# The opening of a cross-attention kernel: slots that begin with four tiles of x, V's first tiles inside the slots

## What was changed

The slots begin at 0. The tiles 4 to 7 of x move to slots 0 to 3, with their loads in slots 0 and 1. V of the first eight context tiles is projected in slots -1 (ahead of the loop) to 6, where it was in 3 to 10; in slot 4 it stands ahead of Q's projection. The weight stream of the first group has a new order that begins with both tiles of Wv, Wq of head 0 and the first context tile; ScalarE issues these four loads, the sync engine the rest. The rope turns of the first four tiles come behind Q's first projection. VectorE's statistics, normalisations and low parts of the first four tiles are interleaved, as are GpSimd's gathers, inverses and low parts. The low parts of Wv move from VectorE to GpSimd.

```diff
--- before.py
+++ after.py
@@ -27,12 +27,12 @@
 MASKED = -3.0e38
-FIRST = -4
+FIRST = 0
 END = PAIRS + 13
...
-X_AT = {-2: 4, -1: 5, 0: 6, 1: 7} | {HALF - 5 + t: 8 + t for t in range(8)}
+X_AT = {t: 4 + t for t in range(4)} | {HALF - 5 + t: 8 + t for t in range(8)}
 ROPE_AT = {t: 4 + t for t in range(4)} | {HALF - 4 + t: 8 + t for t in range(8)}
@@ -43,8 +43,10 @@
+    if -1 <= n < 7:
+        return divmod(n + 1, 4)
     s, t = (n - 3) // 4, (n - 3) % 4
-    return (s, t) if 0 <= s < STEPS and (s // 2) % 2 == 0 else None
+    return (s, t) if 2 <= s < STEPS and (s // 2) % 2 == 0 else None
@@ -74,21 +76,18 @@
-    out = [(FIRST - 1, "q", 0, 0)]
+    out = [(-1, "v", 0, 0), (-1, "v", 1, 0), (-1, "q", 0, 0), (-1, "c", 0, 0), (-1, "c", 0, 1), (0, "c", 0, 2),
+           (0, "c", 0, 3), (0, "k", 0, 0), (0, "q", 0, 1), (1, "q", 0, 2), (1, "c", 1, 0), (2, "q", 0, 3),
+           (2, "c", 1, 1), (2, "c", 1, 2), (3, "c", 1, 3)]
     for G in range(HALVES * GROUPS):
-        for h in range(0 if G else 1, 3):
-            out.append((8 * G - 3 + h, "q", G, h))
-        out.append((8 * G - 2, "k", G, 0))
-        out.append((8 * G + (1 if G == 0 else 0), "q", G, 3))
-        if G % 2 == 0:
-            out.append((8 * G if G == 0 else 8 * G - 4, "v", G, 0))
-            out.append((8 * G + 2, "v", G + 1, 0))
+        if G:
+            out += [(8 * G - 3 + h, "q", G, h) for h in range(4)]
+            out.append((8 * G - 2, "k", G, 0))
+            if G % 2 == 0:
+                out += [(8 * G - 4, "v", G, 0), (8 * G + 2, "v", G + 1, 0)]
         out += [(8 * G + 3, "o", G, 0), (8 * G + 4, "o", G, 1), (8 * G + 8, "o", G, 2), (8 * G + 8, "o", G, 3)]
-    for half in range(HALVES):
-        s = 16 * half
-        for t in range(4):
-            out.append((HALF - 6 + t if half else (-2, -1, 0, 0)[t], "c", s, t))
-            out.append((HALF - 2 + t if half else t + 1, "c", s + 1, t))
+    for t in range(4):
+        out += [(HALF - 6 + t, "c", 16, t), (HALF - 2 + t, "c", 17, t)]
     return sorted(out, key=lambda w: w[0])
@@ -102,7 +101,7 @@
     _, kind, a, _ = STREAM[i]
-    return kind == "c" and a < 2 or kind == "v" and a < 2
+    return kind == "c" and a < 2
@@ -112,8 +111,10 @@
-    out = [("x", T) for T in range(4)]
+    out = [("x", T) for T in range(4)] + [("v", 0)]
     for n in range(FIRST, END):
+        if n == 4:
+            out.append(("v", v_count(*v_tile(n)) - 1))
         if 0 <= n < PAIRS:
@@ -124,7 +125,7 @@
             out.append(("k", n // 4))
-        if v_tile(n):
+        if v_tile(n) and n != 4:
             out.append(("v", v_count(*v_tile(n)) - 1))
@@ -323,6 +324,8 @@
                 for i in streamed(n):
+                    if i < 4:
+                        continue
                     _, kind, a, b = STREAM[i]
@@ -346,11 +349,11 @@
             sp.dma_start(idx.bitcast(I32), pos).then_inc(d_pos, 16)
-            sp.dma_start(acc[:, 0, :], x[0]).then_inc(d_x[0], 16)
-            sp.dma_start(ident[:, :], eye).then_inc(d_eye, 16)
-            for j in range(1, 4):
+            for j in range(4):
                 sp.dma_start(acc[:, j, :], x[j]).then_inc(d_x[j], 16)
-            load_stream(FIRST - 1)
+                if j == 1:
+                    sp.dma_start(ident[:, :], eye).then_inc(d_eye, 16)
+            load_stream(-1)
             for n in range(FIRST, END):
@@ -381,8 +384,8 @@
                     sp.dma_start(bias[:, :], fbias).then_inc(d_bias, 16)
-                if n == FIRST:
-                    for j in range(4, 8):
+                if n in (0, 1):
+                    for j in (2 * n + 4, 2 * n + 5):
                         sp.dma_start(acc[:, j, :], x[j]).then_inc(d_x[j], 16)
@@ -541,12 +544,16 @@
                 turn_x(T)
-            for T in range(4):
-                turn_rope(T)
+            project_v(0, 0)
             for n in range(FIRST, END):
                 m = n - 5
+                if n == 4:
+                    project_v(*v_tile(n))
                 if 0 <= n < PAIRS:
                     project_q(n)
+                if n == 0:
+                    for T in range(4):
+                        turn_rope(T)
                 if 0 <= m < PAIRS:
@@ -624,12 +631,13 @@
+            for i in range(4):
+                _, _, raw, src, loaded, _ = weight(*STREAM[i][1:])
+                act.dma_start(raw, src).then_inc(loaded, 16)
+            high(-1)
             for T in range(4):
                 x_high(T)
-                if T == 0:
-                    high(FIRST - 1)
-            for T in range(4):
-                rope(T)
+
             def exchange(i):
@@ -659,6 +667,9 @@
                 high(n)
+                if n == 0:
+                    for T in range(4):
+                        rope(T)
@@ -727,6 +738,11 @@
                                   XH[:, :, c].bitcast(F32), ALU.subtract).then_inc(v_xl, 1)
+
+            def low(i):
+                hi, lo, raw, _, _, _ = weight(*STREAM[i][1:])
+                dve.wait_ge(a_hi, i + 1)
+                dve.tensor_tensor(lo, raw, hi.bitcast(F32), ALU.subtract).then_inc(v_lo, 1)
@@ -806,12 +822,20 @@
             dve.tensor_copy(idx.bitcast(U32), pw).then_inc(v_idx, 1)
-            for T in range(4):
-                statistics("x", T)
-            for T in range(4):
-                normalise("x", T)
-            for T in range(4):
-                x_low(T)
+            statistics("x", 0)
+            statistics("x", 1)
+            normalise("x", 0)
+            statistics("x", 2)
+            statistics("x", 3)
+            normalise("x", 1)
+            normalise("x", 2)
+            x_low(0)
+            normalise("x", 3)
+            x_low(1)
+            low(3)
+            x_low(2)
+            x_low(3)
+            low(4)
             for n in range(FIRST, END):
@@ -844,9 +868,7 @@
                     if lo_on_dve(i):
-                        hi, lo, raw, _, _, _ = weight(*STREAM[i][1:])
-                        dve.wait_ge(a_hi, i + 1)
-                        dve.tensor_tensor(lo, raw, hi.bitcast(F32), ALU.subtract).then_inc(v_lo, 1)
+                        low(i)
@@ -933,12 +955,10 @@
-            def low(n):
-                for i in streamed(n):
-                    if not lo_on_dve(i):
-                        hi, lo, raw, _, _, _ = weight(*STREAM[i][1:])
-                        pool.wait_ge(a_hi, i + 1)
-                        pool.tensor_tensor(lo, raw, hi.bitcast(F32), ALU.subtract).then_inc(g_lo, 1)
+            def low(i):
+                hi, lo, raw, _, _, _ = weight(*STREAM[i][1:])
+                pool.wait_ge(a_hi, i + 1)
+                pool.tensor_tensor(lo, raw, hi.bitcast(F32), ALU.subtract).then_inc(g_lo, 1)
@@ -974,10 +994,17 @@
-            for T in range(4):
+            gather(0)
+            low(0)
+            inverse("x", 0)
+            low(1)
+            inverse("x", 1)
+            inverse("x", 2)
+            gather(1)
+            low(2)
+            inverse("x", 3)
+            for T in range(2, 5):
                 gather(T)
-                inverse("x", T)
-            low(FIRST - 1)
             for n in range(FIRST, END):
@@ -988,11 +1015,13 @@
                     rotate_q(n - 1)
-                low(n)
+                for i in streamed(n):
+                    if not lo_on_dve(i):
+                        low(i)
                 if n in FFN_AT and not is_last(n):
                     add_bias(FFN_AT[n])
-                if n < 0:
-                    gather(n + 8)
+                if n < 3:
+                    gather(n + 5)
                 if n == HALF - 7:
```

## What the kernel has to compute

```python
# x, ctx (32, 64, 512); Wq, Wo for 32 heads of 128, Wk, Wv for 8 heads; all float32
x = x + xattn(layernorm(x), ctx, pos, mask)
x = x + layernorm(x) @ mxfp4(kernel) + bias
# xattn: q = x@Wq, k = ctx@Wk, v = ctx@Wv, rope on q and k (cos/sin gathered by pos),
#        softmax(q k^T / sqrt(128), masked) @ v, @ Wo
```

## The kernel as it stood

| | |
|---|---|
| median of 3 runs | 1202.66 us (1199.63 to 1207.07) |
| the profiled execution | 1200.87 us, span 1198.6 us, granted clock 0.991 |
| TensorE (PE) busy | 1146.0 us, 96% |
| VectorE (DVE) busy | 799.7 us, 67% |
| ScalarE (ACT) busy | 739.5 us, 62% |
| GpSimd (POOL) busy | 635.4 us, 53% |
| DMA, mean over the span | 53 GB/s; the first of 40 slices 223 GB/s |

### One profiled run, no edit

The page is one execution under the profiler, slowest core; times in us unless marked ns, Lnnn a source line. Parts: engine busy times, 40 slices in busy tenths (PEclk is TensorE's granted clock), DMA queues, the critical chain, the costliest instruction groups (busy, mean ns, idle before and its releaser), DMA issues.

```text
span 1198.6 us, 19666 instructions
## 1 busy us (share of the span) xinstructions
PE 1146.0 (96%) x6308; PEld 972.7 (81%) x6320; DVE 799.7 (67%) x1738; ACT 739.5 (62%) x2297; POOL 635.4 (53%) x522
## 2 busy tenths in 40 slices
PE   3999999899999999999999999999999999999987
PEld 3788788787887788888788888888888888888764
DVE  6677677656767566668778765656566565656576
ACT  3585666656666466667766456766666666765551
POOL 6765544446554454559756455464655455454423
PEclk8999999999999899999999999999999999999999
DMA  7221200102010120123312221010201111010001
GB/s 223 80 65 32 79 15 31 59 31 71 15 65 24 37 65 19 45 89 106 99 51 71 80 80 54 27 54 18 76 5 36 45 43 55 27 54 1 19 9 62
DMA packets 51603, 63.47 MB, mean 53 GB/s; under 512 B 8752, under 2 KB 27312, under 8 KB 51504
## 3 DMA queue, kind: packets, MB, share of 16 engines
q1 hardware_dynamic: 50736, 60.12, 16.1%
q0 software_dynamic: 768, 2.10, 0.6%
HBM read 58.01 MB, written 4.19 MB: 52 GB/s over the span
## 4 chain that ended last, share of the span: by engine, by line
PE 71%; POOL 10%; issue 8%; DVE 5%; ACT 4%; DMA 2%; SPq 0%; ACTq 0%; POOLq 0%; DVEq 0%
PE proj L400 12%; PE proj L401 12%; PE proj L402 12%; PE pS L491 7%; PE pO L400 7%; PE pO L401 7%; PE pO L402 6%; POOL qT L969 2%; POOL t L964 2%; PE pV L518 2%; PE pV L519 2%; PE pT L501 2%; POOL OL L941 2%; ACT pS L678 1%; POOL QL L941 1%
## 5 line engine op out<-in xcount | busy, mean ns | idle before, releaser
L964 POOL TENSOR_TENSOR t<-t,SIN 128x512 f32<-128x512 f32 x128 | 165.0, 1289 | 274.2 <-ACT t L642 274.1
L668 ACT CAST PS<-pT 64x256 fp32r<-64x256 f32 x256 | 94.1, 367 | 330.9 <-PE pV L519 327.6
L400 PE MATMUL proj<-XH,QH 128*128 128x512 f32 x512 | 201.8, 394 | 0.6 <-ACT t L642 0.6
L401 PE MATMUL proj<-XL,QH 128*128 128x512 f32 x512 | 199.9, 390 | 0.0
L402 PE MATMUL proj<-XH,QL 128*128 128x512 f32 x512 | 199.7, 390 | 0.0
L400 PE MATMUL pO<-OH,AH 128*128 128x512 f32 x448 | 180.0, 402 | 0.0
L401 PE MATMUL pO<-OL,AH 128*128 128x512 f32 x448 | 176.7, 394 | 0.0
L402 PE MATMUL pO<-OH,AL 128*128 128x512 f32 x448 | 176.0, 393 | 0.0
L969 POOL TENSOR_TENSOR qT<-qT,t 128x512 f32<-128x512 f32 x128 | 165.6, 1294 | 10.0
L678 ACT ACTIVATE pS<-pS,tiny 128x64 f32<-128x64 f32 x512 | 146.6, 286 | 9.6 <-DVE tiny L874 6.6
L491 PEld LDWEIGHTS pS<-kT,qT 128*128 128x128 f32 x1024 | 131.8, 191 | 24.0 <-issue 14.7
(11 more groups left out here) (130 smaller groups left out, 2604.8 us busy)
## 6 DMA issues: line engine op xcount, KB each, us to landing
QR<-wq SPq DMA_DIRECT2D x64, 256.0 KB, 2.8
OR<-wo SPq DMA_DIRECT2D x64, 256.0 KB, 3.0
acc<-x SPq DMA_DIRECT2D x16, 256.0 KB, 3.3
KR<-wk SPq DMA_DIRECT2D x16, 256.0 KB
CR<-ctxT SPq DMA_DIRECT2D x16, 256.0 KB, 4.2
UR<-wv SPq DMA_DIRECT2D x16, 256.0 KB, 3.5
out<-acc SPq DMA_DIRECT2D x16, 256.0 KB, 2.0
rawx<-x SPq DMA_DIRECT2D x8, 256.0 KB, 2.7
```

The costliest lines, as they stand in the source:

```text
L400: pe.matmul(dst, lh, rh, start=k == 0, stop=False)
L401: pe.matmul(dst, lh, rl, start=False, stop=False)
L668: act.copy(PS[ROWS[i], i, :], pT[ROWS[i], 0:256]).then_inc(a_ph, 1)
L964: pool.tensor_tensor(t2[:, :], t2[:, :], SIN[:, 512 * (s % 2):512 * (s % 2) + 512], ALU.mult).then_inc(g_qs, 1)
```

## On the chip

The edit hardly moved the run time (-0.34%).

Over 20 runs each the changed kernel takes 1198.7 us (1196.91 to 1201.98) and the kernel before 1203.03 us (1198.83 to 1207.31): a ratio of 0.9966, 95% interval 0.9954 to 0.9977. The profiled execution of the changed kernel took 1198.02 us, with a span of 1196.2 us and a granted clock of 0.995; that of the kernel before was one of its quicker ones, so the two traces differ by 2.4 us only. In single executions of either kernel the mean granted clock varies (0.988 to 0.995 over the 20 of the changed kernel), and the time with it, so a difference of 1 or 2 us between two traces may be one of executions.

What follows compares the result with a forecast made beforehand. The prediction took TensorE to bound the kernel once dense work has begun, with the change acting ahead of that. It summed 1202.7 - 8 (earlier start) + 1.5 (new waits) to about 1196 us, range 1189 to 1202 us.

Steps and rivals of the forecast that it cites:

- Dense work begins earlier: Ahead of slot 0: V's, then Q's first projection begin at 15 to 17 us, 9 to 11 us earlier; 7 to 9 us left.
- Weights as a second wait ahead of that projection: Before Q's first projection: weights issued behind eight tiles of x are a wait the change removes; no separate size given.
- New waits of 1 to 2 us: Slots 1 to 4: TensorE and GpSimd each have about 5 us of work, so 1 to 2 us return as waits.
- the V tiles as moved and neutral: V projections, ahead of the loop and in the slots, are only moved; no arithmetic goes away, and no gain is counted.

## Afterwards

### Why the prediction was right, and which of its terms was mis-sized

**Dense work begins earlier: right, a little less than said.** The prediction put V's and then Q's first projection at 15 to 17 us, 9 to 11 us earlier. V's began at 16.05 us and took 2.4 us, so that Q's began at 18.43 us instead of 26.17 us: 7.7 us earlier. With the V tile done by then and the transposes still owed, that is 7.6 us of work, inside the 7 to 9 us that the prediction carried on. The cause is tiles 4 and 5 of x, which stood ahead of the first slot and now pass while TensorE has a projection to do: from the last rope turn at 16.3 us to Q's first matmul at 26.17 us TensorE did nothing but turn these two. Tiles 6 and 7 already passed inside slots 0 and 1. With all four put ahead of the first slot, each finished before the next, the kernel took 1217.1 us, and each cost about 4.8 us, of which TensorE waited for 3.7 to 4.4 us.

**Weights as a second wait ahead of that projection: wrong.** The prediction also named the weights, issued behind eight tiles of x. Wq of the first head was not among them: its low part was ready at 13.3 us in both kernels. Nor did the interleaving bring the first four tiles forward: they are transposed by 15.9 us, where it was 13.2 us. The new order of the loads counts in another way: it has Wv's high part ready at 5.6 us in place of 27.7 us, and so makes the early V tiles possible. By themselves the loads and the interleaving bring no early start: with both kept and the four tiles put ahead, Q's first projection began at 38.3 us. They were not put back one by one, so what each is worth beside the rest stays open.

**New waits of 1 to 2 us: the term that was mis-sized.** The prediction counted 5 us of TensorE and 5 us of GpSimd for each of slots 1 to 4, nothing for VectorE, and took 1.5 us for new waits. The traces show 3.6 us lost by slot 4 (7.6 to 4.0 us of work): waits of 2.9 us for tile 6 of x, 1.3 us for the low part of tile 7 and 0.6 us for ScalarE's copies, against 1.1 us before. (The kernel before also lost 1.1 us to the low clock in its first Q projection, which took 4.05 us against 2.93 us; about as much goes in the changed kernel into items too small to follow.) What goes round is a chain over four engines. K's projection ends at 31.0 us; VectorE's three products with its cosine and sine, the statistics of tile 6 and two low parts of the context, among others, stand in one queue behind it, ahead of the normalisation of tile 6; TensorE gets tile 6 at 40.36 us. VectorE had no idle time from 31.22 to 40.2 us, so its queue, 9.0 us long, set this wait; GpSimd, which the prediction had at 5 us, was busy for 6.4 us without a break and ended 0.3 us before it. Normalising the tile ahead of the low parts took away the 2.9 us wait, brought waits of 1.9 us (for GpSimd's low part of Wq) and 3.6 us in its place, and the kernel took 1202.8 us. Two low parts moved to a later slot together with three of GpSimd's gathers moved ahead brought the start of slot 4 forward by 0.3 us only (1197.3 us), with 1.20 us of wait for tile 6 and 0.49 us for the same low part of Wq left. GpSimd's rotations, which stand ahead of that low part, stayed in place in all of these kernels; what moving them would bring is open.

**Two further losses that the prediction did not have.** In slot 8 TensorE waits 0.8 and 0.7 us for low parts of Wo from GpSimd, and behind that its granted clock was 0.57 between 79 and 83 us: a projection took 4.5 us instead of 2.9 us, which costs 1.6 us. With the two splits made in slots 4 and 5 these waits and that slow stretch were gone, slot 9 began 1.2 us earlier, and the kernel took 1196.5 us, a ratio of 0.9955 to the kernel before whose interval (0.994 to 0.997) overlaps that of the changed kernel. The waits by themselves are hardly a new loss, since in the kernel before slots 4 to 8 had 2.1 us of waits, and in the changed kernel they have 2.5 us; a wait of 0.4 us in slot 11, with delays behind it, took 0.7 us more.

**V early was worth more than a move of work.** The prediction treated the V tiles as moved and neutral, and that is where its account was thinnest. With V's first eight tiles put back in slots 3 to 10, and all else of the change kept, Q's first projection began at 17.4 us, sooner still, and the kernel took 1202.7 us beside 1202.1 us for the kernel before: no gain at all. Slots 0 to 3 then took 34.7 us instead of 30.4 us, though they held four V projections fewer, which is 5.8 us less work: TensorE waited 8.4 us in them and often ran at the lower rate, so that four Q projections took 17.7 us instead of 11.9 us. The prediction's own sum counts nothing for the place of the V tiles, so by it this kernel too would have come out near 1196 us. That the sum came out 2.7 us from the measured time is therefore partly luck: the earlier start that it counts is real, and alone it brings nothing. How the V tiles bring it, by keeping TensorE at work and its clock up, is read from one trace of each kernel and not separated by a run.

**The main cause of the measured 4.3 us**, then: the first projection of Q begins 7.7 us earlier because two tiles of x no longer stand ahead of it, and the V tiles, without which the gain is nil, keep TensorE at work, and its clock up, in slots 0 to 3, which now hold four tiles of x in place of two; about 3.6 us of it is given back as waits by slot 4 and about 2.3 us behind it in the profiled execution. That leaves 1.5 us at slot 12. It is 2.4 us at the end of the traces, the rest of which was not followed. The two profiled executions are 2.85 us apart; up to the medians' 4.3 us it is that the kernel before was profiled in an execution 2.2 us quicker than its median and the changed one in an execution 0.7 us quicker. The sum of the prediction (6.5 us gained, 1196 us) is 2.7 us off the measured 1198.7 us. The waits up to slot 4 were 2.1 us more than it allowed for; what is lost behind slot 4 and what the traces leave open do not add up more closely than that.

The low parts on VectorE show why its queue was so long. They took 0.68 us each with no tensor operation of GpSimd beside them (at 15.23 us), and 2.82 us for two beside its rotation (at 35.99 us); these two alone, at 0.68 us each, would have been 1.5 us shorter, which is an estimate of what GpSimd's company cost in a wait of 2.9 us. The Trainium skill says in "GPSIMD Engine Reference", section "Specifications", that GpSimd's SBUF interfaces are shared with VectorE, with contention when VectorE's instruction has two SBUF inputs or runs in a 2-port mode; this trace agrees, 1.41 us against 0.68 us each.

### What to carry to other kernels

When a serial prologue is moved into the steady slots, ask what TensorE has to do in those slots meanwhile: here moving the tiles of x alone brought nothing (1202.7 us beside 1202.1 us), and only with independent projections beside them did 4.3 us remain. Sum the busy time of every engine for such a slot, VectorE's too, and then follow one tile through the queues of all engines, in the order in which the kernel puts work there: here VectorE's queue held a tile for 9.0 us, and GpSimd's ended 0.3 us before it. A wait found in the profile is not worth its length until it has been taken away: one of 2.9 us came back as two others and a slow clock, while two of 1.5 us together did not come back in the slots that followed.

### What the runs showed of the hardware that was not expected

A gap costs more than itself when the clock falls behind it, and whether it falls varied between near-identical kernels: after a wait of 2.90 us at 40 us, the next Q projection took 3.00 us in the changed kernel, and 4.59 us, with a granted clock of 0.52 between 41 and 43 us, in the kernel in which two splits of Wo stand in slots 4 and 5 and the work up to slot 3 is the same. It fell behind short waits too: in slot 8 of the changed kernel none was longer than 1 us, and the granted clock was 0.50 from 80 to 82 us. Over the opening slow stretches came to 4.6 us between the kernel with V's tiles back in slots 3 to 10 and the kernel before (17.7 against 13.1 us for four Q projections), more than the whole result.

The granted clock of the profile did not show the slow rate at the very start. In the kernel with V's tiles back in slots 3 to 10, Q's first projection ran with matmuls 0.43 us apart from 17.96 to 22.23 us, twice the 0.23 us of later ones, while the clock column reads 1.00 up to 26 us.

VectorE's normalisation, with one tensor input in SBUF, took 0.55 us at 14.16 us of the changed kernel, with no tensor operation of GpSimd beside it, and 1.48 us beside GpSimd's rotation in the kernel that normalised early.
